# Second attention: 152 of 1024 edge columns move from products on TensorE to gathers on GpSimd

**Trace summary.** One profiled execution on the slowest core, in us unless ns is written; L12 is line 12 of the kernel. 1 busy time (PEld: TensorE's weight loads), 2 busy tenths in 40 slices (PEclk: granted clock), 3 DMA queues, 4 the chain that ended last, 5 costly groups with the idle time before them and its releaser, 6 DMA issues. The chain is left out here.

```text
span 3138.2 us, 25440 instructions
## 1 busy us (share of the span) xinstructions
PE 1692.5 (54%) x7316; PEld 1275.1 (41%) x7316; DVE 1844.7 (59%) x3710; ACT 588.9 (19%) x1135; POOL 1879.3 (60%) x1908
## 2 busy tenths in 40 slices
PE   4411510345555541655663545898888979896300
PEld 3311100233434430333442534676666767675200
DVE  7787764877887964666654423333444343347658
ACT  4300000122322320222222411121121212110000
POOL 0000467567777777466704767777777777777470
PEclk9755765677777765778875567999989999998655
DMA  4300203456666565366627432222222222227344
GB/s 155 49 0 18 79 1 106 136 201 216 219 217 207 179 210 167 118 206 212 208 77 239 105 93 42 42 42 42 53 42 52 42 53 42 42 42 207 83 123 152
DMA packets 196576, 354.56 MB, mean 113 GB/s; under 512 B 55276, under 2 KB 160675, under 8 KB 193075
## 3 DMA queue, kind: packets, MB, share of 16 engines
q0 software_dynamic: 73264, 122.14, 17.7%
q1 hardware_dynamic: 73977, 181.57, 16.4%
q10 hardware_dynamic: 49260, 50.05, 4.8%
HBM read 181.47 MB, written 171.59 MB: 113 GB/s over the span
## 5 line engine op out<-in xcount | busy, mean ns | idle before, releaser
L567 POOL DMA_INDIRECT at_ring<-table,e_col x872 | 832.4, 955 | 265.9 <-issue 265.9
L1795 POOL DMA_INDIRECT at_ring<-table,at_idx x792 | 789.9, 997 | 253.5 <-issue 232.9
L1863 PE MATMUL at_psS<-at_ring,at_hot 128*128 128x260 f32 x1584 | 433.3, 436 | 183.4 <-DVEq L1966 171.9
L1863 PEld LDWEIGHTS at_psS<-at_ring,at_hot 128*128 128x128 f32 x1584 | 314.8, 215 | 300.2 <-issue 117.6
L1368 PE MATMUL ffn_psY<-late_space 128*128 128x256 f32 x1568 | 358.3, 390 | 97.3 <-DVE late_space L1420 97.3
L1357 PE MATMUL ffn_psH<-xnT,late_space 128*128 x896 | 360.0, 562 | 69.2 <-ACT late_space L1392 60.7
L1420 DVE TENSOR_TENSOR late_space<-ffn_psY,ffn_b 128x256 f32<-128x256 f32 x196 | 82.6, 424 | 519.3 <-PE ffn_psY L1368 519.0
L1368 PEld LDWEIGHTS ffn_psY<-late_space 128*128 128x128 f32 x1568 | 306.5, 196 | 148.0 <-DVE late_space L1420 100.1
L1357 PEld LDWEIGHTS ffn_psH<-xnT,late_space 128*128 128x128 f32 x896 | 275.2, 310 | 144.2 <-ACT late_space L1392 64.9
L1885 ACT ACTIVATE at_ring<-at_psS 128x520 f32<-128x520 f32 (+1 forms) x432 | 238.0, 567 | 429.6 <-PE at_psS L1863 429.6
L1961 DVE TENSOR_TENSOR at_ring<-at_ring,at_psW 128x1024 f32<-128x1024 f32 (+1 forms) x216 | 231.5, 1127 | 62.4 <-DMA at_ring<-at_sums 40.3
(11 more groups left out here) (367 smaller groups left out, 2327.2 us busy)
## 6 DMA issues: line engine op xcount, KB each, us to landing
at_sums<-at_ring SPq DMA_DIRECT2D x24, 4356.0 KB, 14.2
products<-late_space ACTq DMA_DIRECT2D x28, 896.0 KB, 4.2
late_space<-products SPq DMA_DIRECT2D x16, 896.0 KB, 11.7
at_ring<-table,e_col POOLq DMA_INDIRECT x872
at_ring<-table,at_idx POOLq DMA_INDIRECT x792, 2.9
at_sums<-at_ring SPq DMA_DIRECT2D x16, 768.0 KB, 3.6
late_space<-products ACTq DMA_DIRECT2D x12, 896.0 KB, 11.9
table<-np_rows SPq DMA_DIRECT2D x7, 910.0 KB, 4.3
```

The source lines that it names most:

```text
L567: g.indirect_dma_start(self.ring[z][:, k, 0:TW], None, self.table, bass.IndirectOffsetOnAxis(ap=self.runs.col[:, u * U + k:u * U + k + 1], ...
L1795: g.indirect_dma_start(self.ring[z][:, k, 0:self.TW], None, self.table, bass.IndirectOffsetOnAxis(ap=self.idx[:, z, k:k + 1], axis=0)).the ...
L1863: last = pe.matmul(self.psS[at % 2][:, k - lo, 0:TW], self.hot[:, b, k, :], rows[:, b * self.SUB + k, 0:TW], start=True, stop=True)
```

**Timings so far.**

| what | value |
|---|---|
| time, median of 3 runs | 3138.57 us (3138.21 to 3141.15) |
| profiled execution: its own time | 3139.88 us |
| profiled execution: span | 3138.2 us |
| busy in the span: PE, PEld | 1692.5 us (54%), 1275.1 us (41%) |
| busy in the span: DVE, ACT, POOL | 1844.7 us (59%), 588.9 us (19%), 1879.3 us (60%) |
| POOL's share of the chain that ended last, whole span | 26% |

**Computes.**

```python
h = (x_flat @ W_gat).reshape(M, HEADS, NUM_EXPERTS)
...
e = jax.nn.leaky_relu(a_src[src] + a_dst[dst], negative_slope=0.2)
e_max = jax.ops.segment_max(e, dst, num_segments=M)
ee = jnp.exp(e - e_max[dst])
denom = jax.ops.segment_sum(ee, dst, num_segments=M)
alpha = ee / (denom[dst] + 1e-16)
msg = h[src] * alpha[:, :, None]
agg = jax.ops.segment_sum(msg, dst, num_segments=M).reshape(M, HEADS * NUM_EXPERTS) + b_gat
scores = _layernorm(agg, ln_gamma, ln_beta).reshape(M, HEADS, NUM_EXPERTS).mean(1)
topk_s, topk_i = jax.lax.top_k(scores, TOP_K)
w = jax.nn.softmax(topk_s, axis=-1)
...
for ei in range(NUM_EXPERTS):
    g = jnp.where(topk_i == ei, w, 0.0).sum(-1)
    hh = jax.nn.gelu(x @ W1[ei] + b1[ei], approximate=False)
    out = out + g[..., None] * (hh @ W2[ei] + b2[ei])
```

**Patch.**

`Pick` is removed whole, with its calls on all engines, its table in SBUF and its constant; POOL gathers all 64 columns of each of the 16 units. `Mix` has the space of its third buffer from the beginning, so `begin` asks for three batches of products at once, and `fill`, which brought the third when the picks were done, goes. DVE's order becomes: an expert's products, and behind every second expert one unit. The diff, without the body of `Pick` and without the constant:

```diff
@@ class Attend @@
-    def __init__(self, nc, top, q, ctx, tag, runs, own_edge, carry, table, D, unit, dve_heads, picked):
+    def __init__(self, nc, top, q, ctx, tag, runs, own_edge, carry, table, D, unit, dve_heads):
...
-            for k in range(U - self.picked[u]):
+            for k in range(U):
                 g.indirect_dma_start(self.ring[z][:, k, 0:TW], None, self.table,
...
-        v.wait_ge(self.s_rows[z], 16 * sum(U - self.picked[i] for i in range(z, u + 1, self.RING)))
+        v.wait_ge(self.s_rows[z], 16 * U * (u // self.RING + 1))
...
-class Pick:
...
@@ class Experts @@
-    def tensor(self, pe, between):
+    def tensor(self, pe):
...
                 product(e)
-                between(r, e)
@@ class Mix @@
     def begin(self, a):
         a.dma_start(self.x[:, :, :], self.x_dram.rearrange("(t p) d -> p t d", p=P)).then_inc(self.s_in, 16)
-        for i in range(self.R - 1):
+        for i in range(self.R):
             self.bring(a, i)
-
-    def fill(self, a, s_done):
-        a.wait_ge(s_done, 1)
-        self.bring(a, self.R - 1)
@@ the last stage @@
-                        pick.load(sp)
                         ffn.sync(sp)
...
                         gates.begin(v)
-                        pick.begin_vector(v, ffn.prod_space)
                         spread.vector(v)
                         att.begin_vector(v)
                         ffn.begin_vector(v)
                         for r in range(ffn.rounds):
-                            ffn.vector(v, r, 0)
-                            pick.vector(v, att, r * 4)
-                            att.vector(v, r * 2)
-                            ffn.vector(v, r, 1)
-                            pick.vector(v, att, r * 4 + 1)
-                            ffn.vector(v, r, 2)
-                            pick.vector(v, att, r * 4 + 2)
-                            att.vector(v, r * 2 + 1)
-                            ffn.vector(v, r, 3)
-                            pick.vector(v, att, r * 4 + 3)
-                        for chunk in range(ffn.rounds * 4, pick.chunks - 4):
-                            pick.vector(v, att, chunk)
-                        att.vector(v, att.units - 2)
-                        for chunk in range(pick.chunks - 4, pick.chunks):
-                            pick.vector(v, att, chunk)
-                        pick.end_vector(v)
-                        att.vector(v, att.units - 1)
+                            for e in range(ffn.E):
+                                ffn.vector(v, r, e)
+                                if e % 2 == 0:
+                                    att.vector(v, r * 2 + e // 2)
+                        for u in range(ffn.rounds * ffn.E // 2, att.units):
+                            att.vector(v, u)
                         col.begin_vector(v)
                         col.vector(v)
...
-                        pick.begin_scalar(a)
                         ffn.scalar(a, between)
                         mix.begin(a)
                         for u in range(ffn.rounds * ffn.E // 2, att.units):
                             att.exponents(a, u)
-                        mix.fill(a, pick.s_done)
                         col.scalar(a)
...
-                        pick.begin_tensor(pe)
-                        ffn.tensor(pe, lambda r, e: pick.tensor(pe, r, e))
-                        pick.late_tensor(pe, ffn.rounds)
+                        ffn.tensor(pe)
                         ffn.freed_by_scalar(pe)
                         col.tensor(pe)
```

More of the change, by code:

```diff
@@ L546, in __init__ @@
         self.runs, self.own_edge, self.table, self.D, self.U, self.W, self.J = runs, own_edge, table, D, U, W, J
-        self.units, self.dve_heads, self.F, self.picked = J // U, dve_heads, D // HEADS, picked
+        self.units, self.dve_heads, self.F = J // U, dve_heads, D // HEADS
         self.sums = nc.dram_tensor(f"{tag}_sums", [P * J + 1, W], F32, kind="Internal").ap()
@@ L663, in scalar @@
             last.then_inc(self.s_msg, 1)
-class Pick:
[L670 to L776, removed]
-    def begin_scalar(self, a):
-        for i in range(2):
-            a.wait_ge(self.s_turned, i + 1)
-            a.activation(self.codes[0][0:self.ROUND, i * 512:(i + 1) * 512], self.ps_rows[i][0:self.ROUND, :], ACT.Copy)\
-                .then_inc(self.s_codes, 1)
-        a.wait_ge(self.s_turned, 3)
-        for i, rows in enumerate((self.ROUND, self.n % self.ROUND)):
-            a.activation(self.codes[1][0:rows, i * P:(i + 1) * P], self.ps_node[0:rows, i * P:(i + 1) * P], ACT.Copy)\
-                .then_inc(self.s_codes, 1)
-    def nodes(self, pe, codes, at, i):
-        for k in range(self.COLS):
-            row = i * self.COLS + k
-            last = pe.matmul(self.ps_node[:, k * P:(k + 1) * P], self.first[:, row:row + 1].to_broadcast([P, P]),
-                             codes[:, bass.ds(at, P)], start=True, stop=True)
-        last.then_inc(self.s_node, 1)
-    def tensor(self, pe, r, i):
-        G, per = self.G, self.ROUND // self.COLS
-        pe.wait_ge(self.s_hot, r * (per * G) + (i + 1) * G)
-        self.nodes(pe, self.codes[0], r * P + (i + 1) // per * P, (i + 1) % per)
-        for k in range(self.COLS):
-            self.column(pe, k, i % 2, k, r * self.ROUND + (i * self.COLS + k + 1))
-    def column(self, pe, n, z, k, kept):
-        S, G, D = self.SPAN, self.G, self.D
-        pe.wait_ge(self.s_kept, kept)
-        for g in range(G):
-            for part in range(3):
-                last = pe.matmul(self.ps_rows[n % self.BANKS][:, 0:S * D], self.hot[z][:, g, k * P:(k + 1) * P],
-                                 self.table[:, part, g, :, :], start=(g == 0 and part == 0),
-                                 stop=(g == G - 1 and part == 2))
-        last.then_inc(self.s_out, 1)
-    def late_tensor(self, pe, rounds):
-        G, per, first = self.G, self.ROUND // self.COLS, rounds * (self.ROUND // self.COLS)
-        for chunk in range(first, self.chunks):
-            pe.wait_ge(self.s_hot, (chunk + 1) * G)
-            more = chunk + 1 - first
-            if more < per:
-                self.nodes(pe, self.codes[0], rounds * P, more)
-            elif chunk + 1 < self.chunks:
-                self.nodes(pe, self.codes[1], (more // per - 1) * P, more % per)
-            for k in range(self.COLS):
-                self.column(pe, chunk * self.COLS + k, chunk % 2, k, chunk * self.COLS + k + 1)
-    def hots(self, v, chunk):
-        v.wait_ge(self.s_node, chunk + 1)
-        for g in range(self.G):
-            v.tensor_scalar(self.hot[chunk % 2][:, g, :], self.ps_node[:, :], self.lane[:, g:g + 1], None, ALU.is_equal)\
-                .then_inc(self.s_hot, 1)
-    def vector(self, v, att, chunk):
-        q, S, D = self.q, self.SPAN, self.D
-        q.eng = v
-        if chunk + 1 < self.chunks:
-            self.hots(v, chunk + 1)
-        u, first, many, i = self.chunk[chunk]
-        rows = att.ring[u % att.RING]
-        if i == 0 and u >= att.RING:
-            v.wait_ge(att.s_stored[u % att.RING], 16 * (u // att.RING))
-        tiles = self.c["iota16"][:, 0:S].unsqueeze(1).to_broadcast([P, D, S])
-        for k in range(self.COLS):
-            n = chunk * self.COLS + k
-            v.wait_ge(self.s_out, n + 1)
-            v.scalar_tensor_tensor(out=self.prod[:, k % 2, :, :], in0=tiles, scalar=self.tile[:, n:n + 1],
-                                   in1=self.ps_rows[n % self.BANKS][:, 0:S * D].rearrange("p (d s) -> p d s", d=D),
-                                   op0=ALU.is_equal, op1=ALU.mult).then_inc(self.s_kept, 1)
-            if k % 2:
-                at = first + i * self.COLS + k - 1
-                v.wait_ge(self.s_kept, self.BANKS + n + 1)
-                q.step(v.tensor_reduce(rows[:, at:at + 2, 0:D], self.prod[:, :, :, :], AX_X, ALU.add))
-                q.wait()
-        if (i + 1) * self.COLS == many:
-            space = self.prod.rearrange("p k d s -> p (k d s)")[:, 0:many * D]
-            q.step(v.tensor_tensor(space.rearrange("p (n d) -> p n d", d=D), rows[:, first:first + many, 0:D],
-                                   self.att[:, :].unsqueeze(1).to_broadcast([P, many, D]), ALU.mult))
-            q.wait()
-            q.step(v.tensor_reduce(rows[:, first:first + many, D:D + HEADS],
-                                   space.rearrange("p (n h f) -> p n h f", n=many, h=HEADS), AX_X, ALU.add))
-            q.wait()
-    def end_vector(self, v):
-        v.sem_inc(self.s_done, 1)
@@ L1327, in __init__ @@
         self.prod = prod.rearrange("p (z t d) -> p z t d", z=2, d=DIM)
-        self.b2, self.prod_space, self.spare = sb("b2", [P, E, DIM]), prod, space[:, at[-1]:]
+        self.b2 = sb("b2", [P, E, DIM])
         self.products = nc.dram_tensor("products", [E, n_tiles * P, DIM], F32, kind="Internal").ap()
@@ L1976, in sb @@
         return ctx.enter_context(nc.sbuf_tensor(f"const_{name}", s, dt))
```

(9 more changed lines are left out.)

**Predicted.** POOL's unbroken row of 872 gathers was taken to bound the stage. The 3138.6 us before, plus 190 for 152 more gathers, minus 5 for earlier last scores, minus 4 for a shorter store, gave 3320 us, between 3306 and 3334.

**Effect.** Run time went up by 5.9%.

The changed kernel takes 3325.56 us (median of 8 runs, 3322.21 to 3327.57) against 3139.28 us of the kernel before (8 runs): 1.0591 times as long, 95% interval 1.058 to 1.0603, or 186 us more. Its profiled execution took 3320.37 us with a span of 3318.6 us, which is 180.4 us longer than the one of before.

The account below looks back on a forecast made before the run.

Parts of the forecast that it names:

- 152 more gathers at 1.25 us make 190 us: POOL's row of gathers, on the path that sets the end: 152 more at 1.25 us add 190 us, ending at 3123 us.
- The last scores move up to some 2.5 us behind the last gather: End of the row, last picks gone: last scores 2.5 us behind the last gather instead of 7.3, giving 5 us back.
- The last unit's store is 3 to 4 us shorter: Kernel's end: third batch of products loaded long before, so the store, 7.3 us before, shortens; 4 us taken off the sum.
- The clock may fall, but no buffer is waited for: PE has fewer products, so its clock may fall; two experts fit a unit's 80 us of gathers, so POOL never waits.
- A gather doesn't become cheaper when PE and DVE are quieter: Against the strongest way to end not slower: gathers at 1.07 us instead of 1.25; the same 0.01, faster 0.01.

**Why the prediction was right.**

The time was forecast as 3320 us (3306 to 3334) and is 3325.56 us. The main cause, stated outright: 152 indirect DMAs more on POOL, whose row of gathers sets when the last of the 16 units of edges can be finished. The row grew from 1097.9 to 1289.2 us, by 191.2 us; all the rest of the last stage together changed by -5.2 us. Two runs show the cause from both sides. With the 152 gathers taken out of the changed kernel again, and no picks put in their place, the time went from 3325.56 to 3137.84 us; with the 152 gathers added to the kernel before, all its picks kept, it went to 3327.29 us. So the mechanism held, not only the number; one small term of the sum was wrong, and it makes up most of the 5.6 us by which the forecast was too low.

- **152 more gathers at 1.25 us make 190 us.** Held: 191.2 us, at 1.26 us each as over the whole row before. Neither DVE's nor PE's load moved the median gather (947 ns in both kernels).
- **The last scores move up to some 2.5 us behind the last gather, which gives 5 us back.** Held: the last unit's scores start 1.5 us behind the last gather instead of 7.3, which gives 5.7 us back. The last picks had been the end of the path before, by that little; POOL and the picks were almost level.
- **The last unit's store is 3 to 4 us shorter once the third batch of the experts' products is loaded earlier, out of its way, which gives 4 us.** This is the step that failed. The store became 3.3 us shorter (7.3 to 4.0 us from issue to release), but from its issue to the first fetch of a sum it took 18.1 us before and 18.4 after. POOL's write of the corrected sums also waits for DVE, ACT and PE, which come later than the store in either kernel; that wait grew from 6.8 to 10.1 us and took the gain. With the third batch put back to the late place the store was slow again (7.5 us) and the time the same (3325.08 us). The term was worth 0, and without it the forecast's sum is 3324 us instead of 3320.
- **The clock may fall, but no buffer is waited for.** Held: the granted TensorE clock between 1840 and 2930 us fell from 0.92 to 0.82 of full speed, and no gather waited. PE stood idle longer ahead of its work: its second products of the experts waited 246.5 us for DVE instead of 97.3, while DVE waited 452 us for gathered rows instead of 54.
- **A gather doesn't become cheaper when PE and DVE are quieter.** Held: the shortest is 0.94 us in both kernels.

How to see it in the page alone: before the change the engine that bounds the stage, POOL, shows 7 tenths and PE up to 9, but the 7 is an unbroken row (0.95 us busy, 0.30 us of issue), and the page lists no other wait of the gathers. The 9 on PE towards the end was work beside the path.

The profiled end of such a gather isn't the landing of its rows: in the changed kernel the gather is busy for 0.95 us and the rows land 2.4 us after its issue (median of the 1024). The Trainium skill, page "Perfetto Trace Analysis", section "DMA Instruction — SWDGE (GPSIMD)", says that the profiler's end is where the descriptors are written, not where the data has moved; the trace agrees.

**What to carry to other kernels.**

Where the end of a stage hangs on an unbroken row of equal instructions on one engine, its time is their number times their price: work that takes some of them off that engine is worth their full price, even if it loads engines that look busier, as long as it ends with the row. Here 152 of 1024 gathers replaced by products on PE were worth 186 us. Before a shorter transfer is counted as a gain, look for the wait that ends last at the place where it is used; a second chain that joins there makes the gain zero. A batch of DMA issues in the stream of an engine that also has small work on the path delays that work: twelve loads, 47 to 48 us of ACT's stream, were harmless with 1024 gathers, and made the last unit's scores 3.6 us later once the row was back at 872 gathers and no picks were made.

**What the runs showed of the hardware.**

- An indirect DMA from POOL is priced by the instruction. With 128 rows of 20 floats it is busy for 947 ns (median); with 64 rows for 832 of the 1024 gathers, those took 40 ns less each, and the kernel 3288.91 us instead of 3325.56 (one run). Taken as a line, an estimate from these two, some 0.87 us of the 0.95 don't depend on the rows; the 0.30 us to the next one stayed as it was. In the first attention rows of 260 floats cost about as much (mean 997 ns before, 995 ns after, over 792 gathers). The Trainium skill, page "DMA: Bandwidth & Descriptors", section "Anatomy of one DMA — SWDGE (gpsimd) path", calls the cost of descriptor generation small and says that many descriptors can be emitted before it shows; the 40 ns for 64 rows agree.
- One of the 49 fetches of the sums took 19.49 us before and 19.48 us after instead of 1.00, beside a run of 56 DVE instructions of 22.26 us in all (it began 3.6 us behind the run's start and ended 0.9 us behind its end), and on the path both times. What holds it was not tried.
